# Remainders of expert weights one step behind their high parts, and a tile selection table made in pieces

## The chip, the core and the metric

One core of a Trainium2 chip. The metric is the device time of one execution in microseconds; three executions of the kernel before took 1018.54, 1019.76 and 1025.74 us (median 1019.76). Engines are named as in the profile: PE (TensorE), PEld (its weight load), DVE (VectorE), ACT (ScalarE), POOL (GpSimd), SP (SyncE). Each works through its own instructions in program order, and they wait for one another by semaphores.

## What is computed

Two adaLN layers over 8 batches of 256 tokens of width 256. Layer 0 is an attention of 32 heads and a gated feed-forward, layer 1 an attention and a mixture of 16 experts beside a shared expert. The stage that the change touches is that mixture:

```python
scores = jax.nn.softmax(x @ gate_w.T, axis=-1)
topk_w, topk_ids = lax.top_k(scores, 6)
topk_w = topk_w / (topk_w.sum(-1, keepdims=True) + 1e-20)
combine = jnp.einsum('tk,tke->te', topk_w, jax.nn.one_hot(topk_ids, 16))
# for each expert e:  acc = acc + combine[:, e, None] * swiglu(x, w13[e], w2[e])
out = acc + swiglu(x, sw13, sw2)          # the shared expert
```

## The kernel before

A product in float32 is made of three: a value is split into a high part, rounded to a 32-bit format that PE takes (a Copy on ACT), and the remainder, value less high part (a subtraction on DVE); high x high, high x low and low x high are summed. The same is done with the activations: `hT_ffn_high` by ACT, `hT_ffn_low` by DVE (L1603, the function `x_low`).

**Weights.** The 16 experts are 32 halves n of 608 columns (352 for gate and up, 256 for down), kept in `moe_weights` (`WALL`) as high and low; they lie in reverse order of the experts, so halves 9 to 0 are those of the five last experts, 11 to 15. `high_half(n)` (ACT, L1058) copies the high part, `low_half(n)` (DVE, L1420, for odd n also 64x256 elements by `down_both`, L288) waits for it and makes the remainder. Halves 10 to 31 are made in steps 6 to 27 of the loop below (`late_at`), halves 9 to 0 in steps 32 + `LAST_AT`. For one half both functions are called at the end of the same step. A lot of four halves comes by one DMA from SP (L603), each issued when the lot ahead of it has landed; halves 9 to 4 come by a DMA that ACT issues in step 22 (L1098, after the routed rows have all been sent), halves 3 to 0 by one in step 33 (L1102).

**The loop.** The four engines run the same loop over steps q. Steps 0 to 31 (`NSH` = 32) are the shared expert, two halves for each of 16 token tiles of 128 tokens; steps 32 to 142 are the 111 tiles (`NT`) of routed rows, tile i = q - 32. In step q
- PE transposes the rows of the tile two steps ahead (`xT`, L2131; in the shared steps every other one), multiplies by gate and up for step q+1 (`gate_up`, six matmuls, L2065), transposes back the hidden values of step q (L2095, L2097) and multiplies by down for step q-1 (L2117 to L2121); 15 matmuls in a tile;
- ACT does the high part of those rows (L1055), the tanh of q+1 (L1018), the high part of hid (L1032), the copy of y (L1047), a second copy of a part of hid, the doubling (L1025, it waits for the gating), work of the chains, and `high_half`;
- DVE does `x_low` (L1603), in the tiles the row's weight with the selection table (L1597, L1598), the gating of q+1 in two operations (L1394, then L1397 or L1401), `tile_low` (L1409 or L1411), work of the chains (`SH_DVE`), and `low_half`;
- POOL sends the routed rows of a batch to the experts' places with indirect DMAs (L711, twelve for a batch), and in the tiles adds each tile's y to sums in HBM (L794);
- SP loads the rows of the token tiles, lots of weights, and the rows of tiles (L635), and stores the shared y (L641 for the last three).

**Chains.** Between the steps stand parts of layer 1's attention and of the routing for batches 6 and 7. The order is written out by hand in `SH_PE`, `SH_DVE` and `SH_ACT`: at which step which part. Batch 7's places are ready in step 17 (L1479); the expert table follows in steps 17 and 18 (`tables`, L1490 on, and `tables2`).

**The selection table.** `tile_onehot` (`OH`, 111 tiles x 16 experts in bf16) is 1 where tile i belongs to expert e. It is made by three DVE operations over all 1776 elements: at or past an expert's start (L1518, step 19), at or past its end (L1520, step 21, into `OHT`, which lies in `tile_y`), and the difference (L1522, step 23).

## Time and profile before

| | us | share of the span |
|---|---|---|
| the profiled execution | 1019.37 | |
| its span | 1017.6 | |
| PE busy | 865.8 | 85% |
| DVE busy | 704.6 | 69% |
| ACT busy | 476.1 | 47% |
| POOL busy | 446.6 | 44% |

The span runs from the first to the last instruction. Attention and feed-forward of layer 0 fill it up to about 630 us; the shared steps run from there to about 736, the tiles to 979, the last sums to the end. A row of a timeline gives start and duration in us, the engine, the line, the operation with what it writes and reads, and in brackets the idle time of the engine before it with what ended it. Rows of one line that follow each other closely are merged, with their count behind an x.

### The profile page before, as it was taken

The page shows a single profiled execution, that of the slowest core. Times are in us where ns is not written, and L with a number is a line of the kernel's source. Part 1 is how long each engine was busy: PE and PEld are TensorE (multiplying, and loading weights), DVE is VectorE, ACT ScalarE, POOL GpSimd, SP SyncE. Part 2 cuts the span into 40 slices and gives each one's busy share as a digit, 9 for nine tenths or more (in the row PEclk, how much of TensorE's full clock was granted, in tenths as well). Part 3 has the DMA queues.
Part 4 walks back from the last instruction along what each step waited for, and adds up shares of the span by engine and source line. Part 5 has one row for each costly group of instructions (what it writes and reads, how often), then busy time and mean ns, then how long its engine had stood idle before and what let it go on. Part 6 is the DMA issues. An engine that isn't in the chain of part 4 may idle for free. (4 is left out here: it accounts for less than half of the span.)

```text
span 1017.6 us, 20846 instructions
## 1 busy us (share of the span) xinstructions
PE 865.8 (85%) x6418; PEld 695.8 (68%) x6418; DVE 704.6 (69%) x2203; ACT 476.1 (47%) x1259; POOL 446.6 (44%) x478
## 2 busy tenths in 40 slices
PE   0687879999999999999998978976789999999940
PEld 0333665766767768667676677876778999999940
DVE  0574573675866957958778576679777787777838
ACT  0223316334354273353443633654566667666730
POOL 0142105042244462553443545445046777777740
PEclk9975998989989899999999999998999999999975
DMA  9893390741911101110111022853466888888767
GB/s 356 301 342 91 125 304 8 252 139 52 310 42 41 37 29 36 59 36 29 37 41 38 23 70 76 275 187 111 145 145 116 146 143 145 142 146 136 136 126 257
DMA packets 72792, 133.03 MB, mean 131 GB/s; under 512 B 8144, under 2 KB 63056, under 8 KB 71264
## 3 DMA queue, kind: packets, MB, share of 16 engines
q1 hardware_dynamic: 45296, 57.39, 18.5%
q0 software_dynamic: 20592, 28.72, 15.7%
q10 hardware_dynamic: 6800, 45.60, 13.2%
q8 instruction: 57, 0.93, 0.4%
q14 instruction: 47, 0.39, 0.1%
HBM read 96.13 MB, written 77.51 MB: 171 GB/s over the span
## 5 line engine op out<-in xcount | busy, mean ns | idle before, releaser
L794 POOL DMA_INDIRECT ffn_sums<-tile_y,tile_index x111 | 171.9, 1549 | 97.1 <-DVE tile_index L1598 37.9
L2065 PE MATMUL psum<-moe_weights,hT_ffn_high 128*128 (+1 forms) x572 | 130.1, 350 | 18.8 <-DVE hT_ffn_low L1603 18.7
L1283 DVE TENSOR_REDUCE minus_max<-psum 128x2 f32<-128x512 f32 (+1 forms) x192 | 119.1, 683 | 14.0 <-PE psum L1906 7.1
L711 POOL DMA_INDIRECT expert_rows<-token_rows,places x96 | 98.3, 1024 | 52.2 <-DVE places L1479 26.7
L680 POOL TENSOR_TENSOR hid_low<-hid,hid_high 128x256 fp32r<-128x256 f32 x64 | 47.4, 740 | 143.3 <-ACT hid_high L847 143.2
L2065 PEld LDWEIGHTS psum<-moe_weights,hT_ffn_high 128*128 128x128 f32 x572 | 91.4, 194 | 22.5 <-issue 20.5
L1354 DVE COPY ctx_raw<-psum 128x256 f32<-128x256 f32 x64 | 27.1, 424 | 80.6 <-PE psum L1961 80.1
L1603 DVE TENSOR_TENSOR hT_ffn_low<-psum,hT_ffn_high 128x256 fp32r<-128x256 f32 x127 | 53.9, 424 | 33.3 <-ACT hT_ffn_high L1055 32.8
L1901 PE MATMUL psum<-mask_bf,ident_bf 128*128 128x256 bf16 (+1 forms) x192 | 49.2, 326 | 28.5 <-DVE minus_max L1283 19.1
L2065 PE MATMUL psum<-moe_weights,hT_ffn_low 128*128 (+1 forms) x286 | 70.9, 330 | 0.0
L1018 ACT ACTIVATE hid<-psum 128x176 f32<-128x176 f32 x143 | 45.2, 316 | 47.2 <-PE psum L2065 45.2
L1661 PE MATMUL psum<-hT_ffn_high,w_high 128*128 128x256 f32 x256 | 60.1, 319 | 2.4 <-ACT hT_ffn_high L834 1.8
L740 POOL TENSOR_SCALAR_AFFINE_SELECT probs<-probs 128x512 f32<-128x512 f32 x64 | 39.9, 645 | 47.5 <-ACT probs L986 31.2
L1032 ACT ACTIVATE hid_high<-psum 128x256 fp32r<-128x256 f32 x143 | 55.1, 385 | 7.9 <-PE psum L2097 7.0
L1394 DVE SCALAR_TENSOR_TENSOR hid<-hid,psum 128x176 f32<-128x176 f32 x143 | 48.0, 336 | 15.3 <-ACT hid L1018 4.4
L1047 ACT ACTIVATE tile_y<-psum 128x256 f32<-128x256 f32 x111 | 42.7, 385 | 30.9 <-PE psum L2121 30.7
L2131 PE MATMUL psum<-ident,tile_rows 128*128 128x128 f32 x254 | 49.8, 278 | 5.9 <-DMA tile_rows<-rows_kept 3.5
L1661 PE MATMUL psum<-hT_ffn_high,w_low 128*128 128x256 f32 x256 | 54.6, 297 | 0.0
L1901 PEld LDWEIGHTS psum<-mask_bf,ident_bf 128*128 128x128 bf16 x192 | 16.9, 99 | 54.9 <-DVE minus_max L1283 37.9
L1661 PE MATMUL psum<-hT_ffn_low,w_high 128*128 128x256 f32 x256 | 54.4, 297 | 0.0
L1025 ACT ACTIVATE hid<-hid 128x64 f32<-128x64 f32 x143 | 36.4, 254 | 38.5 <-DVE hid L1397 31.4
L2117 PE MATMUL psum<-moe_weights,hid_high 112*128 (+1 forms) x143 | 53.9, 377 | 0.3 <-DVE hid_low L1411 0.3
(279 smaller groups left out, 2487.0 us busy)
## 6 DMA issues: line engine op xcount, KB each, us to landing
expert_rows<-in_padrows ACTq DMA_DIRECT2D x8, 4608.0 KB, 24.9
tile_rows<-expert_rows SPq DMA_DIRECT2D x111, 144.0 KB
moe_raw<-in_moe SPq DMA_DIRECT2D x6, 1216.0 KB, 7.7
acc_rows<-ffn_sums SPq DMA_DIRECT2D x24, 256.0 KB, 6.3
ffn_sums<-in_padrows ACTq DMA_DIRECT2D x2, 2048.0 KB, 36.0
setup_area<-in_wmod SPq DMA_DIRECT2D x2, 1536.0 KB, 12.8
w_raw<-in_w SPq DMA_DIRECT2D x1, 2048.0 KB, 21.8
setup_area<-in_wo SPq DMA_DIRECT2D x1, 2048.0 KB, 9.2
```

What stands on the lines that cost most here:

```text
L680: po.tensor_tensor(HL[i][:, :], HB[i][:, :], HH[i][:, :].bitcast(F32), ALU.subtract)\
L711: po.indirect_dma_start(xs[:, :], bass.IndirectOffsetOnAxis(ap=IDX[par][:, tt, k:k + 1], axis=0), HR[:, par, tt, :], None).then_inc(sent[p ...
L794: po.indirect_dma_start(acc[i % SUMS][:, :], bass.IndirectOffsetOnAxis(ap=IX[:, i:i + 1], axis=0), YS[:, i % 4, :], None, compute_op=ALU.a ...
L1032: nc.scalar.activation(HH[q % 3][:, :], BK[h_bank(q)][:, 0:T], ACT.Copy, scale=0.5 if q < NSH else 1.0).then_inc(s["high"], 1)
L1283: dve.tensor_reduce(to, B_MAX[gg].rearrange("p (r t) -> p r t", r=REP if u == 0 else 2), AX.X, ALU.max, negate=True).then_inc(s["max_done" ...
L1394: dve.scalar_tensor_tensor(hid, hid, 1.0, bank[:, 0:INNER], ALU.add, ALU.mult).then_inc(s["act1"], 1)
L1603: dve.tensor_tensor(HFL[:, u % 2, :], BK[a_bank(u)][:, 0:D], HFH[:, u % 2, :].bitcast(F32), ALU.subtract)\
L1661: ins = mm(out, w[wi], m[mi], start=first, stop=last)
L1901: mm(bank, IDB[:, :], spread(mk, 1, heads), start=True, stop=False, skip_group_check=True)
L2065: ins = mm(out, x(k, xs_), w(k, ws), start=(n == 0), stop=(n == 5), skip_group_check=True)
L2117: mm(out, hi[0:A, 0:P], w(0, 0, A), start=first, stop=False, skip_group_check=True)
L2131: ins = nc.tensor.transpose(BK[a_bank(u)][:, k * P:(k + 1) * P], XT[:, u % 4, k * P:(k + 1) * P], ident)
```

## The change

Three things, all in the order of work on DVE and ACT:

1. `low_half` of halves 10 to 31 is called one step behind `high_half` (`late_at(q - 1)`).
2. Halves 9 to 0 are no longer made in steps 28 to 33 and 39 to 42. ACT's `high_half` now stands in tiles 2, 6, 18, 22, 34, 38, 50, 54, 66 and 70; DVE makes each remainder in two parts, columns 0 to 175 one tile later and the others (with the 64x256 part for odd n) two tiles later. PE waits for two more halves at tiles 15, 31, 47, 63 and 79.
3. The selection table is made in seven pieces of 16 tiles (the last of 15), each by the same three operations on 256 elements: piece 0 in steps 19, 20 and 21, pieces 1 to 6 in tiles 0 to 17. `OHT` lies in `wk1` instead of `tile_y`.

Nothing moves on PE, POOL and SP; their instructions are the same in the same order.

```diff
-            OHT = YS[:, :, :].rearrange("p a d -> p (a d)").bitcast(BF16)[:, 0:NT * EXP].rearrange(
-                "p (i e) -> p i e", e=EXP)
+            OHT = WK1[:, :, :].rearrange("p k n -> p (k n)").bitcast(BF16)[:, 0:EXP * EXP].rearrange("p (i e) -> p i e", e=EXP)
...
-                  19: [("from_start", B7)], 21: [("past_end", B7)], 23: [("onehot", B7)]}
+                  }
...
-        LAST_AT = [-4, -3, -2, -1, 0, 1, 7, 8, 9, 10]
-        LAST_USED = 15
+        LAST_AT = [2, 6, 18, 22, 34, 38, 50, 54, 66, 70]
+        LAST_USED = {15 + 16 * n: NLATE + 2 * n + 2 for n in range(5)}
+        OH_STEPS = {19: (0, 0), 20: (0, 1), 21: (0, 2)}
+        OH_STEPS.update({NSH + n: (1 + n // 3, n % 3) for n in range(18)})
...
-                        sp.wait_ge(s["onehot"], 1)
+                        sp.wait_ge(s["onehot"], (NT + EXP - 1) // EXP)
...
+                    act.wait_ge(ld_last, 16)
                     act.dma_start(RAW[0][:, :, 1, :], moe[:, 0:SHH, :]).then_inc(ld_last, 16)
...
-            def low_half(n):
+            def low_half(n, first=True, last=True):
 
-                lows[0] += 1
+                lows[0] += 1 if first else 0
                 dve.wait_ge(late_high, lows[0])
                 cols = WCOLS if n % 2 == 0 else WIDE
-                ins = dve.tensor_tensor(WALL[:, n, 1, 0:cols], raw_half(n)[:, 0:cols], WALL[:, n, 0, 0:cols].bitcast(F32),
+                lo, hi = 0 if first else WIDE // 2, cols if last else WIDE // 2
+                ins = dve.tensor_tensor(WALL[:, n, 1, lo:hi], raw_half(n)[:, lo:hi], WALL[:, n, 0, lo:hi].bitcast(F32),
                                         ALU.subtract)
-                if n % 2:
+                if last and n % 2:
                     ins = down_both(dve, n)
-                ins.then_inc(late_low, 1)
+                if last:
+                    ins.then_inc(late_low, 1)
...
+                lo, hi = EXP * piece, min(EXP * piece + EXP, NT)
+                part = OH[:, lo:hi, :]
+                past = OHT[:, 0:hi - lo, :]
...
                 if n == 0:
-                    st(dve, dve.tensor_tensor(OH[:, :, :], at, starts, ALU.is_ge))
+                    st(dve, dve.tensor_tensor(part, at, starts, ALU.is_ge))
                 if n == 1:
-                    st(dve, dve.tensor_tensor(OHT, at, ends, ALU.is_ge))
+                    st(dve, dve.tensor_tensor(past, at, ends, ALU.is_ge))
                 if n == 2:
-                    dve.tensor_tensor(OH[:, :, :], OH[:, :, :], OHT, ALU.subtract).then_inc(s["onehot"], 1)
-                    dve.wait_ge(s["onehot"], 1)
+                    dve.tensor_tensor(part, part, past, ALU.subtract).then_inc(s["onehot"], 1)
+                    dve.wait_ge(s["onehot"], piece + 1)
...
-                n = late_at(q)
+                if q in OH_STEPS:
+                    onehot(order, *OH_STEPS[q])
+                n = late_at(q - 1)
                 if n is not None:
                     low_half(n)
-                if q - NSH in LAST_AT:
-                    low_half(LATE_AT - 1 - LAST_AT.index(q - NSH))
+                for back in (1, 2):
+                    if q - NSH - back in LAST_AT:
+                        low_half(LATE_AT - 1 - LAST_AT.index(q - NSH - back), first=back == 1, last=back == 2)
...
-                if i == LAST_USED:
-                    pe.wait_ge(late_low, HALVES)
+                if i in LAST_USED:
+                    pe.wait_ge(late_low, LAST_USED[i])
```

On DVE, from step 19's table operation to step 21's, before:

```order
L1518 TENSOR_TENSOR tile_onehot<-route_tables,tile_ends 128x1776
L1420 TENSOR_TENSOR moe_weights<-moe_raw,moe_weights 128x352
L288 TENSOR_TENSOR moe_weights<-moe_raw,moe_weights 64x256
L1603 TENSOR_TENSOR hT_ffn_low<-psum,hT_ffn_high 128x256
L1394 SCALAR_TENSOR_TENSOR hid<-hid,psum 128x176
L1397 TENSOR_TENSOR hid<-hid,psum 128x176
L1409 SCALAR_TENSOR_TENSOR hid_low<-psum,hid_high 128x256
L1420 TENSOR_TENSOR moe_weights<-moe_raw,moe_weights 128x608
L1394 SCALAR_TENSOR_TENSOR hid<-hid,psum 128x176
L1397 TENSOR_TENSOR hid<-hid,psum 128x176
L1409 SCALAR_TENSOR_TENSOR hid_low<-psum,hid_high 128x256
L1520 TENSOR_TENSOR tile_y<-route_tables,tile_ends 128x1776
```

and now (a few lines of the kernel have moved: L1423 and L287 are the remainder, L1608 is `x_low`, L1396, L1399 and L1411 are gating and `tile_low`, L1525 and L1527 the table, `wk` is `OHT`), up to the end of step 21's `tile_low`:

```order
L1525 TENSOR_TENSOR tile_onehot<-route_tables,tile_ends 128x256
L1423 TENSOR_TENSOR moe_weights<-moe_raw,moe_weights 128x608
L1608 TENSOR_TENSOR hT_ffn_low<-psum,hT_ffn_high 128x256
L1396 SCALAR_TENSOR_TENSOR hid<-hid,psum 128x176
L1399 TENSOR_TENSOR hid<-hid,psum 128x176
L1411 SCALAR_TENSOR_TENSOR hid_low<-psum,hid_high 128x256
L1527 TENSOR_TENSOR wk<-route_tables,tile_ends 128x256
L1423 TENSOR_TENSOR moe_weights<-moe_raw,moe_weights 128x352
L287 TENSOR_TENSOR moe_weights<-moe_raw,moe_weights 64x256
L1396 SCALAR_TENSOR_TENSOR hid<-hid,psum 128x176
L1399 TENSOR_TENSOR hid<-hid,psum 128x176
L1411 SCALAR_TENSOR_TENSOR hid_low<-psum,hid_high 128x256
```

An operation of 128x1776 has become one of 128x256, step 20 has one too, and the remainder of step 19's half (128x608 and so on) stands a step later.

On DVE in the tiles, from tile 3's `tile_low` to the weight of a row in the next step, before:

```order
L1411 TENSOR_TENSOR hid_low<-psum,hid_high 128x256
L1603 TENSOR_TENSOR hT_ffn_low<-psum,hT_ffn_high 128x256
L1597 ISA tile_rows,route_tables<-tile_rows,tile_onehot 128x16
L1597 ISA route_tables 128x1
L1598 CAST tile_index<-tile_rows 128x1
```

and now:

```order
L1413 TENSOR_TENSOR hid_low<-psum,hid_high 128x256
L1525 TENSOR_TENSOR tile_onehot<-route_tables,tile_ends 128x256
L1423 TENSOR_TENSOR moe_weights<-moe_raw,moe_weights 128x176
L1608 TENSOR_TENSOR hT_ffn_low<-psum,hT_ffn_high 128x256
L1602 ISA tile_rows,route_tables<-tile_rows,tile_onehot 128x16
L1602 ISA route_tables 128x1
L1603 CAST tile_index<-tile_rows 128x1
```

Tile 3 had neither a table operation nor a remainder; it has one of each now.

## Rows read from the trace of the kernel before

**Rows 1.** The page of the profile: its first line.
```profile
span 1017.6 us, 20846 instructions
```

**Rows 2.** Busy time by stretch: stretch, us, PE, PEld, DVE, ACT, POOL, PEclk, DMA, GB/s.
```profile
633.00:673.50 40.50, 33.19 (x217) 31.10 (x217) 28.61 (x97) 22.52 (x73) 21.50 (x25) 0.92 0.82 264
673.50:736.00 62.50, 47.05 (x291) 43.25 (x289) 49.78 (x143) 34.10 (x102) 18.71 (x16) 0.90 0.39 129
736.00:775.00 39.00, 33.20 (x212) 28.38 (x213) 29.71 (x114) 24.85 (x77) 17.15 (x11) 1.00 0.60 127
775.00:970.00 195.00, 194.94 (x1409) 189.63 (x1408) 154.43 (x657) 135.04 (x470) 144.65 (x94) 1.00 0.81 141
```

**Rows 3.** The waits of 673.5 to 736: us in total, times, longest.
```profile
PE psum L2065 <- DVE hT_ffn_low L1603: 12.1, 7, 3.2
DVE moe_weights L1420 <- ACT moe_weights L1058: 8.4, 11, 1.8
```

**Rows 4.** The timeline of DVE, late shared steps: start us, us, what, idle before.
```profile
719.83 0.33 DVE L1394 SCALAR_TENSOR_TENSOR hid<-hid,psum 128x176 f32<-128x176 f32 x1
...
721.46 0.79 DVE L1420 TENSOR_TENSOR moe_weights<-moe_raw,moe_weights 128x608 fp32r<-128x608 f32 x1 [0.59 <-ACT moe_weights L1058]
...
723.80 0.53 DVE L1420 TENSOR_TENSOR moe_weights<-moe_raw,moe_weights 128x352 fp32r<-128x352 f32 x1 [0.59 <-ACT moe_weights L1058]
...
725.21 0.34 DVE L1394 SCALAR_TENSOR_TENSOR hid<-hid,psum 128x176 f32<-128x176 f32 x1
```

**Rows 5.** The timeline of PE, two late shared steps.
```profile
725.48 0.80 PE L2065 MATMUL psum<-moe_weights,hT_ffn_high 128*128 128x352 f32 x4
...
727.40 0.89 PE L2065 MATMUL psum<-moe_weights,hT_ffn_high 128*128 128x352 f32 x4
```

**Rows 6.** The waits of 775 to 970.
```profile
DVE hT_ffn_low L1603 <- ACT hT_ffn_high L1055: 28.2, 94, 0.6
```

**Rows 7.** The timeline of SP's queue: two of its loads of weights.
```profile
661.96 0.38 SPq L603 DMA_DIRECT2D moe_raw<-in_moe  x1
...
672.26 0.38 SPq L603 DMA_DIRECT2D moe_raw<-in_moe  x1
```

**Rows 8.** The timeline of PE: transposition of token tile 7.
```profile
673.14 0.69 PE L2131 MATMUL psum<-ident,tile_rows 128*128 128x128 f32 x2 [3.52 <-DMA tile_rows<-rows_kept]
```

**Rows 9.** The timeline of DVE: expert table (L1490, L1492), selection table.
```profile
695.04 0.42 DVE L1490 TENSOR_TENSOR tile_y<-psum,route_tables 128x256 f32<-128x256 f32 x1
695.50 0.42 DVE L1492 TENSOR_REDUCE tile_ends<-tile_y 128x16 f32<-128x256 f32 x1
...
702.80 2.00 DVE L1518 TENSOR_TENSOR tile_onehot<-route_tables,tile_ends 128x1776 bf16<-128x1776 f32 x1
...
709.45 2.00 DVE L1520 TENSOR_TENSOR tile_y<-route_tables,tile_ends 128x1776 bf16<-128x1776 f32 x1
...
717.39 1.07 DVE L1522 TENSOR_TENSOR tile_onehot<-tile_onehot,tile_y 128x1776 bf16<-128x1776 bf16 x1
```

**Rows 10.** The timeline of ACT: the tanh behind step 22's load.
```profile
716.08 0.32 ACT L1018 ACTIVATE hid<-psum 128x176 f32<-128x176 f32 x1 [1.67 <-DMA expert_rows<-token_rows,places]
```

**Rows 11.** The timeline of POOL: first, slow and last send of batch 7.
```profile
695.41 0.96 POOL L711 DMA_INDIRECT expert_rows<-token_rows,places  x1 [17.07 <-DVE places L1479]
...
703.07 2.56 POOL L711 DMA_INDIRECT expert_rows<-token_rows,places  x1 [0.30 <-issue]
...
709.73 2.56 POOL L711 DMA_INDIRECT expert_rows<-token_rows,places  x1 [0.30 <-issue]
712.59 0.96 POOL L711 DMA_INDIRECT expert_rows<-token_rows,places  x1 [0.30 <-issue]
```

**Rows 12.** The timeline of PE, tiles: rows of tile 4, tiles 9 and 13.
```profile
746.08 0.44 PE L2131 MATMUL psum<-ident,tile_rows 128*128 128x128 f32 x2 [1.59 <-DMA tile_rows<-expert_rows]
...
760.43 0.89 PE L2065 MATMUL psum<-moe_weights,hT_ffn_high 128*128 x4
...
772.26 0.91 PE L2065 MATMUL psum<-moe_weights,hT_ffn_high 128*128 x4 [0.39 <-DVE hT_ffn_low L1603]
```

More of the change, by code:

```diff
@@ L1510, in tables2, with onehot @@
                 dve.tensor_scalar(TAB[:, 1:2], TS[:, 3:4], float(EXP - 1), None, ALU.add).then_inc(s["tab_ready"], 1)
-            def onehot(st, n):
-                at = spread(RFL[:, 0:NT].rearrange("p (i a) -> p i a", a=1), 2, EXP)
-                ends, starts = (spread(TE[:, i:i + 1, :], 1, NT) for i in (1, 2))
+            def onehot(st, piece, n):
+                lo, hi = EXP * piece, min(EXP * piece + EXP, NT)
+                part = OH[:, lo:hi, :]
+                past = OHT[:, 0:hi - lo, :]
+                at = spread(RFL[:, lo:hi].rearrange("p (i a) -> p i a", a=1), 2, EXP)
+                ends, starts = (spread(TE[:, i:i + 1, :], 1, hi - lo) for i in (1, 2))
                 if n == 0:
-                    st(dve, dve.tensor_tensor(OH[:, :, :], at, starts, ALU.is_ge))
+                    st(dve, dve.tensor_tensor(part, at, starts, ALU.is_ge))
                 if n == 1:
-                    st(dve, dve.tensor_tensor(OHT, at, ends, ALU.is_ge))
+                    st(dve, dve.tensor_tensor(past, at, ends, ALU.is_ge))
                 if n == 2:
-                    dve.tensor_tensor(OH[:, :, :], OH[:, :, :], OHT, ALU.subtract).then_inc(s["onehot"], 1)
-                    dve.wait_ge(s["onehot"], 1)
+                    dve.tensor_tensor(part, part, past, ALU.subtract).then_inc(s["onehot"], 1)
+                    dve.wait_ge(s["onehot"], piece + 1)
             def chain(what, b):
@@ L1573, in chain @@
                     tables2(order)
-                if what in ("from_start", "past_end", "onehot"):
-                    onehot(order, ("from_start", "past_end", "onehot").index(what))
             start0(0)
```

## The prediction

> **What bounds the kernel now.** I read the span first, then the busy time by stretch, then what waits for what, then single rows. The span is 1017.6 us [rows 1]; the profiled execution took 1019.37 us, so 1.8 us lie around the span, and it stands 0.4 us under the median of the three runs (1019.76). The change touches nothing ahead of step 6 of the shared expert (about 656 us) and nothing behind the last tile. In the stretch of the tiles, 775 to 970 us, PE is busy all the time, 1409 matmuls at 15 a tile, so 93.9 tiles at 2.08 us each; nothing that DVE, ACT or POOL give up there shortens anything [rows 2]. What can be won lies before: from 673.5 to 736 us PE works 47.1 of 62.5 us, and from 736 to 775 us 33.2 of 39.0, a ceiling of 15.4 + 5.8 = 21.2 us. DVE is the engine with the least room there (49.8 busy and 8.4 waiting for ACT of the 62.5), and PE's largest wait is for DVE's hT_ffn_low, 12.1 us [rows 2, 3]. So DVE's program order sets the pace from 673.5 to 736 us, and each low half that waits for its high half holds back the x_low and the gating queued behind it, for which PE and then ACT wait.
>
> The clean case is the pair of steps from 719.83 to 725.21 us: 5.38 us, with two waits of 0.59 us in front of L1420 [rows 4]. Without them DVE would need 4.20 us. PE needs 1.92 us for a step without a transposition of rows [rows 5] and at most the tile's 2.08 us for one with it, so 4.0 us a pair. In the tiles DVE is busy 154.4 / 93.9 = 1.64 us of 2.08, so 0.44 us are free, and 0.30 us of that shows as the wait for ACT's x_high [rows 2, 6].
>
> **Up to 673 us: nothing.** Low halves of steps 6 to 11 wait too, but the stretch ends at a DMA. SP issues each lot of weights when the one ahead has landed, at 661.96 and 672.26 us [rows 7]; the rows of token tile 7 stand in the queue behind the first of them, and PE waits 3.52 us for them until 673.14 [rows 8]. If DVE is early, this wait is longer. I take 0; the other end is 2.5 us, the waits of this stretch before it.
>
> **Steps 12 to 16.** Of the eleven waits (8.4 us) in 673.5 to 736 us [rows 3] nine are of 0.59 us as in [rows 4], 5.3 us; the other 3.1 us belong to steps 12 and 13, where ACT has modulate2 and exp2 of batch 7 ahead of the high half. Taking DVE's wait away doesn't make ACT earlier, and the next tanh stands behind that high half on ACT as before. Bounds 0 and 3.1 us; near the lower end I take 0.6, and 0.6 for step 16, which is a clean wait: 1.2 us.
>
> **Steps 17 to 22.** DVE gives up two operations of 2.00 us and does three pieces instead. Of 128x256 elements one takes 0.42 us and the next begins 0.46 us after it; the bf16 one of 1776 elements takes 1.07 us, so a piece of it some 0.3 us [rows 9]. A piece of three is 1.2 us, and steps 20 and 22 lose a wait of 0.59 us each. That makes DVE earlier by 4.0 - 1.2 + 1.2 = 4.0 us by the end of step 22. But at step 22 ACT waits for the routed rows of batch 7 before it issues a load, 1.67 us until 716.08 [rows 10], and these are sent by POOL one after another from 695.41 us on: twelve sends at 0.96 + 0.30 = 1.26 us, except two that took 2.56 [rows 11]. Both began some 0.3 us into one of DVE's two 2.00 us operations and ended 0.8 us behind it [rows 9, 11], so the two cost 2 x 1.60 = 3.2 us. The sends are what bounds this part: without the long operations the last ends 3.2 us sooner, and more cannot be won. I take 3.2 us; if the sends stayed as they are it would be 0. The Trainium skill (SBUF — State Buffer, "Who interferes with whom") says that a VectorE instruction with two inputs in SBUF and a GpSimd instruction that reads SBUF exclude each other, the second waiting to the end of the first. By that rule these two sends waited as the rows show, and the same holds for every piece in the tiles, see the last rival.
>
> **Step 23** loses the third operation, 1.07 us [rows 9], in front of everything: 1.1 us.
>
> **Steps 24 to 29.** Three pairs like [rows 4]; What ACT does between one tanh and the next (high part, y, the doubling behind DVE's gating, the high half) has to fit into the same time. I take 4.3 us for a pair in place of 5.38: 3 x 1.05 = 3.1 us. Bounds: 3.9 us (PE's 4.0 a pair) and 0.
>
> **Entry to the tiles, steps 30 to 33.** Four low halves (0.79 us, or 0.53 + 0.42) and their waits leave steps 30 to 33, where steps took near 3 us against 2.1 without them: 0.9 us each for two steps. The next doesn't count: the row load of tile 4 is issued by SP only behind the store of the last shared result, which follows ACT's last shared y; PE waited 1.59 us for it until 746.08 [rows 12], and will wait some 2.5. So 1.8 us. The load of the last four weight halves, issued by ACT in step 33, competes with the rows of tiles 5 to 7 and can now start a little earlier: 0.5 us.
>
> **Steps 39 to 42.** Before, four low halves with 0.59 us of waiting each stood here; from 760.43 to 772.26 us four tiles took 11.83 us [rows 12]. They go to 2.2 us each, 8.8: 3.0 us. Bounds 0 and 3.5 (at 2.08 each).
>
> **What is put into the tiles.** Six pieces of 1.2 us over tiles 0 to 17, a mean of 0.41 us a tile against 0.44 free [rows 2, 9]: just hidden behind PE. The ten halves are each cut in two over two steps, two halves to 16 tiles. An element costs (2.00 - 0.42) / 1520 = 1.04 ns and an operation 0.15 us besides [rows 9], so 176 columns 0.34 us, 432 columns 0.60, and the 64x256 part 0.42. Only the halves of tiles 3, 4, 7 and 8 fall on one-hot pieces: 0.34 + 0.76 + 0.34 + 0.60 = 2.0 us with nothing free. Bounds 0 and 2.0; PE's wait for tile 4's rows covers a part, and I charge 0.8 us. ACT's high half comes once in four steps or more and is off the path. The cover is PE's; if it is gone, see the rival below.
>
> **Sum.** 1.2 + 3.2 + 1.1 + 3.1 + 1.8 + 0.5 + 3.0 - 0.8 = 13.1 us. 1019.4 - 13.1 = 1006.3; I predict 1006 us. Own range of this case 1002 to 1011.
>
> **Rivals.**
> - *ACT takes the wait over (23%).* With DVE free, the round through ACT (tanh, gate, double, high half) plus its wait for DVE sets 4.9 us a pair, not 4.3. Then the pairs give 1.4 us, steps 12 to 16 nothing, the entry 0.9, steps 39 to 42 2.2: 0 + 3.2 + 1.1 + 1.4 + 0.9 + 0.5 + 2.2 - 0.8 = 8.5 us, 1011 us. For it: ACT is busy 34 of 62.5 us only [rows 2], but nearly all of it in this one round. Against it: ACT's doubling now waits for DVE, not for PE.
> - *More than counted (10%).* The 2.5 us before 673 us count as well, steps 12 and 13 give 2.5, and PE, held at 0.90 mean granted clock in 673.5 to 736 us [rows 2] by its idle time, stays at 2.4 GHz and gains 1.5: 19.0 us, 1000 us.
> - *No change (4%).* The chain through the lots, POOL's sends unshortened, SP's load of tile 4 and the last y pins all that DVE gives: only steps 39 to 42 stay, less the charge: 1017 us.
> - *Slower: DVE becomes the bound of the tiles (5%).* The six pieces are 7.4 us and the ten halves, cut in two, 10.2 (8.6 whole, and ten times 0.15 for an operation's fixed part). If PE stood still for all of it, the loss is 17.6 us, against 13.1 + 0.8 won: 3.7 us slower, 1023. It decides once less than a fifth of these 17.6 us is hidden. Against it: 0.44 us free in each of 93.9 tiles [rows 2].
> - *POOL becomes the bound of the tiles.* POOL is busy 144.65 / 93.9 = 1.54 us a tile [rows 2], and the next can start 0.30 us later as in [rows 11], 1.84 of 2.08 us. If each of twelve 0.42 us pieces holds a scatter back in full, twelve tiles take 2.26 us: 12 x 0.18 = 2.2 us lost, less the lead of four y buffers that POOL may fall behind by. That gives 1008.5 us at most and lies in the range of the first case (its chance, some 8%, is in it). It is what the rule of the Trainium skill cited above would bring here.
>
> **How the numbers follow.** The first case has 58%. About 1% (10 us) is what a measurement of this kernel can tell from no change, so 1009.2 us is the border. Faster by over 1%: most of the first case (0.53), the one above it (0.10) and a fifth of ACT's (0.05): 0.68. Slower by over 1%: 0.03, the far part of the slower rival. Same: 0.29. The range of 1000 to 1013 us holds the first case, most of ACT's and half of the larger one: 0.58 + 0.20 + 0.05 = 0.83.
>
> **What would show it.** DVE's wait for ACT's high halves, 8.4 us in 11 waits, near zero; POOL's sends of batch 7 all at 0.96 us and ACT's wait at step 22 still there, 1 to 2 us; pairs of late shared steps at 4.3 us; PE's wait for the rows of tile 7 of the shared expert longer than 3.52 us and still ending at about 673; PE's wait for tile 4's rows 2 to 3 us; tiles 0 to 17 at 2.1 us but for the one with that wait; about 2.08 us after it, as before. Wrong would make it: DVE's pieces showing as PE's wait for hT_ffn_low in the tiles, or pairs near 4.9 us.

## The result, and the profile after

The kernel after took 1015.31 us (median of 13 runs, 1010.46 to 1020.40), the kernel before, in runs on the same chip, 1023.83 (13 runs, 1018.54 to 1027.43): ratio 0.9938, 95% interval 0.9915 to 0.9960 (the two medians alone give 0.9917, inside that interval). A second set gave 0.9904 (0.9868 to 0.9940). That is faster by 0.6 to 1.0%, where I forecast 1006 us and faster by over 1%; 1015.31 lies above my range of 1000 to 1013. An execution more than 1.5% above the fastest of its kernel counts as slow and is left out of the ratios, and one profile below, the first of run 13's kernel, is of such an execution.

The page of the kernel after, first lines:

```profile
span 1015.8 us, 20892 instructions
## 1 busy us (share of the span) xinstructions
PE 871.3 (86%) x6418; PEld 699.7 (69%) x6418; DVE 704.2 (69%) x2231; ACT 477.5 (47%) x1259; POOL 444.9 (44%) x478
```

Busy time by stretch, kernel after, columns as in [rows 2]:

```profile
633.00:673.50 40.50, 34.73 (x234) 32.66 (x234) 28.40 (x98) 21.43 (x69) 21.16 (x24) 0.92 0.73 233
673.50:736.00 62.50, 50.63 (x329) 46.71 (x328) 53.10 (x167) 36.73 (x113) 20.34 (x21) 0.92 0.46 154
736.00:775.00 39.00, 35.77 (x228) 32.58 (x227) 30.22 (x125) 24.02 (x78) 20.58 (x13) 0.91 0.66 138
775.00:970.00 195.00, 195.00 (x1394) 187.40 (x1393) 158.63 (x675) 138.35 (x472) 143.78 (x94) 1.00 0.81 139
```

Two things stand out. From 673.5 to 736 us PE makes 329 matmuls where it made 291 [rows 2]. And from 775 to 970 us PE is busy all 195 us, as before, but makes 1394 matmuls, not 1409: the same work goes slower behind a full bar, which the busy share hides. Records of a few matmuls can be missing from a trace, but the times below say the same.

To see where, I took for both kernels the time at which PE starts to transpose the rows of a tile (`xT`, one row of the PE timeline each; it stands two steps ahead of the tile's own step). The rows of the kernel after that bound the stretches up to tile 4, and the last one:

```profile
660.25 0.38 PE L2139 MATMUL psum<-ident,tile_rows 128*128 128x128 f32 x2
...
678.03 0.69 PE L2139 MATMUL psum<-ident,tile_rows 128*128 128x128 f32 x2 [2.07 <-DMA tile_rows<-rows_kept]
...
731.12 0.38 PE L2139 MATMUL psum<-ident,tile_rows 128*128 128x128 f32 x2
...
741.03 0.44 PE L2139 MATMUL psum<-ident,tile_rows 128*128 128x128 f32 x2 [1.72 <-DMA tile_rows<-expert_rows]
...
769.51 0.38 PE L2139 MATMUL psum<-ident,tile_rows 128*128 128x128 f32 x2
...
969.57 0.38 PE L2139 MATMUL psum<-ident,tile_rows 128*128 128x128 f32 x2
```

These are token tiles 4 and 7, and tiles 0, 4, 15 and 110 of the routed rows. The same rows of the kernel before begin at 652.15, 673.14 [rows 8], 732.60, 746.08 [rows 12], 774.59 and 972.11 us. Each kernel was profiled a second time, so each cell has two numbers (us):

| from xT to xT | steps | before | after | gain | forecast |
|---|---|---|---|---|---|
| start to token tile 4 | to 5 | 652.2, 659.5 | 660.3, 659.1 | none of the change's | 0 |
| token tile 4 to 7 | 6-11 | 21.0, 19.5 | 17.8, 19.4 | 1.6 | 0 |
| 7 to 14 | 12-25 | 49.8, 49.8 | 44.8, 43.1 | 5.9 | 6.5 |
| 14 to tile 0 | 26-29 | 9.7, 10.6 | 8.3, 8.4 | 1.8 | 2.1 |
| tile 0 to 4 | 30-33 | 13.5, 12.5 | 9.9, 10.6 | 2.7 | 1.8 |
| 4 to 8 | 34-37 | 10.0, 9.8 | 12.1, 11.9 | -2.1 | +0.5 |
| 8 to 15 | 38-44 | 18.5, 18.4 | 16.4, 16.4 | 2.1 | 3.0 |
| (charge for what DVE does in tiles) | | | | | -0.8 |
| token tile 4 to tile 15 | 6-44 | 122.4, 120.5 | 109.3, 109.7 | 12.0 | 13.1 |
| tile 15 to 110 | 45-139 | 197.5, 197.3 | 200.1, 200.1 | -2.6 | 0 |

In all 9.4 us, which lies between what the two ratios say (6.3 us, at most 8.7 by its interval, and 9.8 us). Three misses remain: a base that was too low, a loss of 2.6 us in tiles 15 to 110, and the loss of 2.1 us in tiles 4 to 8.

### The profile page after: what moved, and what is told of

Read it like the earlier page. It is cut to its first block and busy times, and to the rows that moved or that the text cites. A ratio compares the mean times of both kernels' runs of the same rounds, so it can differ in the third digit from the quotient of the medians.

```text
span 1015.8 us, 20892 instructions
## 1 busy us (share of the span) xinstructions
PE 871.3 (86%) x6418; PEld 699.7 (69%) x6418; DVE 704.2 (69%) x2231; ACT 477.5 (47%) x1259; POOL 444.9 (44%) x478
## 5 line engine op out<-in xcount | busy, mean ns | idle before, releaser
L2073 PEld LDWEIGHTS psum<-moe_weights,hT_ffn_high 128*128 128x128 f32 x572 | 92.1, 195 | 10.5 <-issue 8.0
L1608 DVE TENSOR_TENSOR hT_ffn_low<-psum,hT_ffn_high 128x256 fp32r<-128x256 f32 x127 | 53.8, 424 | 36.9 <-ACT hT_ffn_high L1056 35.9
L1396 DVE SCALAR_TENSOR_TENSOR hid<-hid,psum 128x176 f32<-128x176 f32 x143 | 47.9, 335 | 17.6 <-ACT hid L1019 10.6
L2139 PE MATMUL psum<-ident,tile_rows 128*128 128x128 f32 x254 | 49.8, 278 | 4.7 <-DMA tile_rows<-expert_rows 2.6
L1978 PE MATMUL psum<-q_stack,k_stack 26*128 26x512 f32 x128 | 47.5, 541 | 7.3 <-issue 5.2
```

What stands on the lines that cost most here:

```text
L1396: dve.scalar_tensor_tensor(hid, hid, 1.0, bank[:, 0:INNER], ALU.add, ALU.mult).then_inc(s["act1"], 1)
L1608: dve.tensor_tensor(HFL[:, u % 2, :], BK[a_bank(u)][:, 0:D], HFH[:, u % 2, :].bitcast(F32), ALU.subtract)\
L1978: ins = mm(out, KST[R, c, 0:P], QST[R, c, 2 * chunk:2 * chunk + 2, :], start=True, stop=True)
L2073: ins = mm(out, x(k, xs_), w(k, ws), start=(n == 0), stop=(n == 5), skip_group_check=True)
L2139: ins = nc.tensor.transpose(BK[a_bank(u)][:, k * P:(k + 1) * P], XT[:, u % 4, k * P:(k + 1) * P], ident)
```

## The experiments

Ratios are against the kernel before, run on the same chip in the same set, with the 95% interval; "stage" is token tile 4 to tile 15, "tail" tile 15 to 110, from one profile each. Runs 9 to 12 and the second one of 13 were made on two other chips than the rest. The two profiles of the kernel before differ by 2 us in the stage and by 0.2 in the tail.

**1 to 3. The parts alone.** The kernel before with only the one-step lag of halves 10 to 31:

```diff
-                n = late_at(q)
+                n = late_at(q - 1)
```

> The kernel before, with one part of the change: the remainders of halves 10 to 31 one step behind their high parts. Measured on the stretch from the transposition of token tile 4 to that of tile 15 (before 122.4 us, with the whole change 109.3) and from there to that of tile 110 (before 197.5, with the whole change 200.1). Theory A (POOL's sends of routed rows bound steps 17 to 22, ACT's wait there takes what DVE gives): the first stretch gets 3 to 5 us shorter, ACT's wait at step 22 grows above its 1.67 us, the two sends of 2.56 us stay. Theory B (DVE's order alone sets the pace, each wait taken away is won): 8 us shorter. Second stretch unchanged in both.

Measured: 0.9964 (0.9937 to 0.9991), stage 115.8, tail 197.3. Then the changed kernel with the old places of the last ten halves and no lag, that is the table in pieces alone:

> The kernel before, with one part of the change: the selection table in seven pieces, six of them in tiles 0 to 17. Theory A (the sends bound): no send of 2.56 us, first stretch 4 to 5 us shorter by steps 17 to 23, less about 1 us that the pieces cost in tiles 0 to 12, where remainders still stand beside them; 3 to 4 us in all. Theory B: the pieces are not hidden in the tiles and cost 5 us or more, so the first stretch is no shorter. Second stretch unchanged in both, but for the last pieces in tiles 15 to 17.

Measured: 0.9989 (0.9971 to 1.0007), stage 120.3, tail 197.0. And the last ten halves in the tiles alone, the table whole:

```diff
-        LAST_AT = [-4, -3, -2, -1, 0, 1, 7, 8, 9, 10]
+        LAST_AT = [2, 6, 18, 22, 34, 38, 50, 54, 66, 70]
```

> The kernel before, with one part of the change: halves 9 to 0 made in tiles 2 to 70, remainders in two parts, with the table and the lag of the other halves as before. Theory A (a half made within the tiles costs 0.3 to 0.4 us of PE's time, ten of them 3 to 4): first stretch 5 to 6 us shorter, second stretch 2 to 3 us longer, as with the whole change. Theory B (the second stretch grew with the whole change by something else, such as PE's pace in that execution): second stretch at 197.5 us.

Measured: 0.9979 (0.9954 to 1.0005), stage 117.8, tail 200.2. Against 121.5, the mean of the two profiles of before, the stage gains 5.7, 1.2 and 3.7 us: 10.6, near the 12.0 of all three. The lag gave more than theory A's 3 to 5 us and less than B's 8; the table gave less than the 3 to 4 us expected, and neither its stage nor the ratios of the second and third run can be told from no gain. The loss in the tail comes with the third part alone.

**4. The changed kernel again.**

> The changed kernel once more, word for word. In its first profile everything up to the transposition of token tile 4 came 8.1 us later than in the kernel before (660.25 against 652.15 us), where no instruction differs. Theory A (run to run): here that time lies anywhere between 650 and 662 us, and so for the three kernels beside it. Theory B (the changed program makes layer 0 slower): it is again near 660 us, and near 652 in the kernels with the old table and halves. In both the stretch from there to tile 15 is 109 to 110 us and from there to tile 110 is 200.

Measured: 0.9904 (0.9868 to 0.9940), the second columns of the table above. The stretches behind tile 4 repeat within 0.3 us, those ahead of it less well.

**5. The load of halves 3 to 0 twelve tiles later.** In the kernel before ACT issued it at 746.00 us, behind the loads of three tiles' rows that SP had issued from 742.95 on (tiles 4 to 6); in the kernel after it is issued at 739.77, behind only one of them (738.88), and the rows of tile 5 (740.03) and on run beside the weights. PE's timeline of the kernel after, the rows of tiles 4 to 7 and the gate and up behind tile 5's:

```profile
741.03 0.44 PE L2139 MATMUL psum<-ident,tile_rows 128*128 128x128 f32 x2 [1.72 <-DMA tile_rows<-expert_rows]
...
744.99 0.69 PE L2139 MATMUL psum<-ident,tile_rows 128*128 128x128 f32 x2 [0.90 <-DMA tile_rows<-expert_rows]
745.33 1.52 PE L2073 MATMUL psum<-moe_weights,hT_ffn_high 128*128 x4
...
748.73 0.63 PE L2139 MATMUL psum<-ident,tile_rows 128*128 128x128 f32 x2
749.01 1.14 PE L2073 MATMUL psum<-moe_weights,hT_ffn_high 128*128 x4
...
751.14 0.38 PE L2139 MATMUL psum<-ident,tile_rows 128*128 128x128 f32 x2
```

Its busy time, and that of the experiment, from 736 to 745 and 745 to 752 us (columns as in [rows 2]), then for the kernel after the 5 us ahead of tile 4's rows, two short stretches between its two waits, and tile 4 to tile 8:

```profile
736.00:745.00 9.00, 6.38 (x42) 5.54 (x40) 5.76 (x24) 4.83 (x16) 1.62 (x1) 0.87 0.55 179
745.00:752.00 7.00, 7.00 (x36) 6.91 (x37) 4.01 (x17) 3.43 (x12) 3.13 (x2) 0.67 0.62 145
736.03:741.03 5.00, 3.28 (x26) 3.03 (x25) 3.91 (x16) 2.85 (x10) 0.54 (x1) 1.00 0.25 64
741.03:742.60 1.57, 1.57 (x10) 1.31 (x10) 0.58 (x4) 0.50 (x2) 1.08 (x1) 1.00 0.85 245
742.60:744.09 1.49, 1.49 (x7) 1.15 (x6) 1.22 (x4) 0.59 (x2) 0.00 (x0) 0.54 0.98 370
741.03:753.15 12.12, 11.22 (x60) 10.52 (x61) 6.92 (x28) 6.19 (x19) 4.90 (x4) 0.72 0.76 204
```

with the load later (tile 4's rows come at 734.82 there, so the clock is to be compared and not the busy time):

```profile
736.00:745.00 9.00, 8.71 (x59) 7.51 (x58) 7.52 (x33) 6.21 (x19) 4.82 (x3) 1.00 0.66 126
745.00:752.00 7.00, 6.91 (x45) 5.67 (x44) 5.51 (x26) 4.90 (x16) 4.56 (x3) 1.00 0.74 123
```

```diff
-                if q == NSH + 1:
+                if q == NSH + 14:
```

> The changed kernel with ACT's load of halves 3 to 0 issued in step 46 instead of 33. Theory A (this load, which now starts before the rows of tiles 5 to 7 are asked for, holds them back, and PE's clock falls behind the two waits): the stretch from the transposition of tile 4 to that of tile 8, 12.1 and 11.9 us with the whole change and 10.0 before, is 8.5 to 9 us; PE's mean granted clock there is 1.00; the wait for tile 4's rows (1.7 us) stays. Theory B (the wait for tile 4 alone makes the clock fall): still 11 us or more.

Measured: 0.9916 (0.9885 to 0.9948), stage 106.0, tail 201.1; tiles 4 to 8 in 9.04 us, not 12.1. In the kernel after the granted clock stood at 0.67 of full speed over 745 to 752 us, so at the lower level (1.2 GHz, half of the full 2.4) for part of it, and four matmuls took 1.52 us in place of 0.89. It had fallen about 1.6 us behind the first wait (1.00 up to 742.60, then 0.54), so ahead of the second, which began at 744.09. With the load later the wait for tile 5's rows is gone, and the clock is 1.00 throughout. The wait for tile 4's rows stays, 1.67 us, so it isn't the load's. The tail took 1 us more than in the kernel after.

Is the low clock the load's doing too? Run 7 below has the load where the kernel after has it, the same first wait and a longer second one, and keeps the full clock, with PE as busy ahead of the first wait (3.28 of 5.00 us in both). Its rows of tiles 4 and 5, the 5 us ahead of them, and tile 4 to tile 8:

```profile
741.42 0.44 PE L2139 MATMUL psum<-ident,tile_rows 128*128 128x128 f32 x2 [1.72 <-DMA tile_rows<-expert_rows]
...
745.30 0.44 PE L2139 MATMUL psum<-ident,tile_rows 128*128 128x128 f32 x2 [1.35 <-DMA tile_rows<-expert_rows]
```

```profile
736.42:741.42 5.00, 3.28 (x25) 3.03 (x24) 3.91 (x16) 2.82 (x10) 0.54 (x1) 1.00 0.25 66
741.42:751.66 10.24, 8.89 (x60) 8.12 (x61) 6.79 (x28) 6.16 (x19) 4.89 (x4) 1.00 0.85 236
```

So the two costs can be told apart. With both waits and the full clock (runs 6, 7 and 10) tiles 4 to 8 take 10.2 to 10.5 us, so the wait for tile 5 costs 1.2 to 1.5 us of the 9.04 without it; with the low clock besides, 11.9 to 12.4, another 1.4 to 2.2 (both profiles of the kernel after, runs 3, 8, 9 and 11). And the low clock needs no early load: the last profile of run 13 has it (0.82 from tile 4 to tile 8, 9.66 us) behind a single wait of 1.73 us, where run 12, with the same instructions up to there, keeps 1.00 behind one of 1.67. What decides whether the clock falls behind the wait for tile 4 stays open.

**6. ACT's high half in two parts** (columns 0 to 175 at tile a, the rest at a+1), each at the place of the whole one, right ahead of the rows' high part:

> The changed kernel with ACT's high halves 9 to 0 in two parts as well, 176 columns in tile 2 and so on, the other 432 a tile later. Theory A (the stretch from tile 15 to 110 grew from 197.5 to 200.1 us because ACT's 0.7 us copy delays the high part of the rows two tiles ahead and with it DVE's x_low): 198 to 198.7 us. Theory B (DVE's remainders cost it): 200 us as before. Before tile 15 little changes.

Measured: 0.9924 (0.9895 to 0.9953), stage 110.5, tail 199.8. In the kernel after each half has one long tile (2.3 to 2.6 us); here two or three are a little long. The tail is the same within 0.3 us, and theory A, as put there, expected 198 to 198.7: cutting the copy without moving it gives nothing. The stage is no better than in the kernel after because token tiles 4 to 7 took 20.95 us in this profile.

**7. ACT's wait for the sends four steps later** (`q == NSH - 10` to `q == NSH - 6`).

> The changed kernel with ACT's load of halves 9 to 4, and the wait for POOL's sends in front of it, in step 26 instead of 22. Theory A (the sends bound steps 17 to 22 through this wait, 2.6 us with the whole change): no such wait; the stretch from token tile 7 to tile 0 is 2 to 2.5 us shorter than with the whole change (53.1 us after the change, 59.5 before). Theory B (DVE's order bounds these steps too): shorter by under 0.5 us.

Measured: 0.9925 (0.9887 to 0.9963), stage 107.1, tail 200.2. In the kernel after ACT waits ahead of the tanh of step 23:

```profile
718.10 0.32 ACT L1019 ACTIVATE hid<-psum 128x176 f32<-128x176 f32 x1 [2.63 <-DMA expert_rows<-token_rows,places]
```

That wait is gone in the experiment (token tiles 12 to 14 in 8.89 us, not 11.54), but ACT's load is now issued at 723.49, ahead of SP's first tile rows at 724.63, and PE waits for them, in the experiment's timeline:

```profile
731.45 0.44 PE L2139 MATMUL psum<-ident,tile_rows 128*128 128x128 f32 x2 [2.42 <-DMA tile_rows<-expert_rows]
```

Token tile 14 to tile 0 takes 10.91 us in place of 8.33: what one wait gives the next takes. In the kernel before ACT's wait for the sends is not there in every execution: its second profile has 0.18 us in front of the same tanh, where the first has 1.67 [rows 10].

**8. The whole remainder one tile behind** instead of in two parts one and two behind.

> The changed kernel with the remainders of halves 9 to 0 whole, one tile behind the high half. Theory A (ACT's copy is what costs in the tiles): the stretch from tile 15 to 110 stays at 200.1 us, within 0.5. Theory B (DVE's work costs it, and cutting it is what keeps the cost low): 201.5 us or more.

Measured: 0.9948 (0.9918 to 0.9978), stage 108.5, tail 202.2, so the cut in two is worth 2.1 us of the tail, as theory B of this run had it: DVE's work is not free either when it comes whole.

**What one half costs.** The kernel after around the high half that stands in tile 18; ACT, then DVE, then PE:

```profile
782.99 0.70 ACT L1059 ACTIVATE moe_weights<-moe_raw 128x608 fp32r<-128x608 f32 x1
783.59 0.37 ACT L1056 ACTIVATE hT_ffn_high<-psum 128x256 fp32r<-128x256 f32 x1
```

```profile
782.64 0.42 DVE L1413 TENSOR_TENSOR hid_low<-psum,hid_high 128x256 fp32r<-128x256 f32 x1
784.00 0.42 DVE L1608 TENSOR_TENSOR hT_ffn_low<-psum,hT_ffn_high 128x256 fp32r<-128x256 f32 x1 [0.94 <-ACT hT_ffn_high L1056]
...
785.51 0.33 DVE L1423 TENSOR_TENSOR moe_weights<-moe_raw,moe_weights 128x176 fp32r<-128x176 f32 x1
```

```profile
784.41 0.38 PE L2139 MATMUL psum<-ident,tile_rows 128*128 128x128 f32 x2
784.67 0.91 PE L2073 MATMUL psum<-moe_weights,hT_ffn_high 128*128 x4
...
785.82 0.30 PE L2103 MATMUL psum<-ident,hid 128*128 128x128 f32 x1
...
786.85 0.38 PE L2139 MATMUL psum<-ident,tile_rows 128*128 128x128 f32 x2
```

The 0.70 us copy stands ahead of the rows' high part, DVE waits 0.94 us for that where the mean is 0.30 [rows 6], gating comes late, and from one tile's rows to the next PE takes 2.44 us (784.41 to 786.85), where 2.08 is the mean. The remainder itself comes later, at 785.51. This makes theory A (ACT's copy costs) against theory D (DVE has no room for the remainder). Three runs tell them apart.

**9. The copy moved** behind the rows' high part, in three parts over three tiles, remainders one and three tiles behind:

```diff
+                for back in (0, 1, 2):
+                    if q - NSH - back in LAST_AT:
+                        n = LATE_AT - 1 - LAST_AT.index(q - NSH - back)
+                        act.wait_ge(ld_last, 16 if n >= SHH else 32)
+                        high_half(n, back)
```

> The changed kernel with ACT's high part of the last ten halves cut into three parts (columns 0 to 175, 176 to 391, 392 to 607) over three tiles, each part behind the high part of the rows of the tile two steps ahead instead of ahead of the next step's; DVE's remainder in the same two parts, one and three tiles behind. Theory A (each half costs tiles 15 to 110 some 0.3 us because ACT's copy of 0.70 us stands ahead of hT_ffn_high, so DVE's hT_ffn_low and PE's gate_up come late): the stretch from tile 15 to tile 110 goes from 200.1 us to 197.3 to 198. Theory D (DVE's remainder is what has no room, whatever ACT does): it stays at 199.5 to 200.5. Up to tile 15 no difference beyond 0.5 us. By A the ratio to the kernel before is some 0.989, by D 0.992.

Measured: 0.9882 (0.9833 to 0.9930), tail 197.45, as before the change; stage 111.7, 2 us longer than in the kernel after, with waits of 2.01 and 2.05 us for the rows of tiles 4 and 5. ACT's timeline there:

```profile
781.48 0.37 ACT L1056 ACTIVATE hT_ffn_high<-psum 128x256 fp32r<-128x256 f32 x1
781.74 0.34 ACT L1060 ACTIVATE moe_weights<-moe_raw 128x176 fp32r<-128x176 f32 x1
```

**10. The copy made twice** (DVE waits for the second).

> The changed kernel with ACT's high part of each of the last ten halves made twice, one copy behind the other, DVE waiting for the second. Theory A (ACT's copy is what costs): each of the eight halves in tiles 18 to 70 costs up to 0.7 us more, so tiles 15 to 110 go from 200.1 to 203 to 206 us. Theory D (DVE's remainder is what costs, the copy is hidden): 200 to 201 us.

Measured: 1.0019 (0.9985 to 1.0053), stage 107.9, tail 207.45: 7.4 us more for eight copies behind tile 15, 0.92 each. That is more than the 0.7 us of a copy and above theory A's 203 to 206; the second copy also waits for the first to end. In its timeline of DVE the row behind the copies, with its wait:

```profile
782.21 0.42 DVE L1615 TENSOR_TENSOR hT_ffn_low<-psum,hT_ffn_high 128x256 fp32r<-128x256 f32 x1 [1.69 <-ACT hT_ffn_high L1056]
```

**11. The remainder in quarters**, none over 0.42 us, one to four tiles behind; the copy as in the kernel after.

> The changed kernel with DVE's remainder of the last ten halves in three or four parts of at most 0.42 us over the three or four tiles behind the high part, instead of 0.34 and 0.60 (or 0.34 + 0.42) in two; ACT's copy as in the changed kernel. Theory D (DVE's remainder costs where it is over the 0.44 us that DVE has free in a tile): no part is over it any more, and tiles 15 to 110 go from 200.1 to 197.5 to 198. Theory A (ACT's copy costs): 200 as before, and the long step stays the one at the copy.

Measured: 0.9934 (0.9906 to 0.9963), stage 109.8, tail 200.4, unchanged. With 9 and 10 that decides for A: what costs is a copy ahead of the rows' high part. D is not empty (run 8 lost 2.1 us with a whole remainder), but at the changed kernel's cut finer pieces gain nothing. Run 9 both moved the copy and cut it in three; run 6 shows that a cut alone, in two, doesn't help, but a whole copy behind the rows' high part was not run.

**12. A better kernel: the moved copy, and the last ten halves loaded one by one by SP,** each behind a tile's rows, with no load and no wait left on ACT:

```diff
+                if i in LAST_LOAD:
...
+                        sp.wait_ge(ld_last, 16 * (LATE_AT - 1 - n))
+                    sp.dma_start(raw_half(n), moe[:, n, :]).then_inc(ld_last, 16)
```

> The changed kernel with the three-part copies behind the rows' high part (as in the run with the copy in the gap), and with the last ten halves loaded one by one by SP, each behind the rows of a tile (8, 11, 17, 21 and so on) instead of by ACT in two loads of six and four halves in steps 22 and 33; their high parts stand in tiles 8, 11, 18, 22, 34, 38, 50, 54, 66 and 70. Gone are ACT's wait at step 22 (2.6 us in the changed kernel; taken alone it gave 2.65 us and lost them again to the load that then stood ahead of tile 0's rows), PE's waits of 1.7 and 0.9 us for the rows of tiles 6 and 8 and the low granted clock behind them. By theory A: steps 12 to 14 of the row transpositions 8.9 us, tile 4 to 8 9.0 us, tiles 15 to 110 197.5 us; 2.6 + 2.9 + 2.5 = 8 us less than the changed kernel from token tile 4 to tile 110, ratio to the kernel before 0.983. By theory D 5.5 us less, 0.986. If loads one by one hold up the tiles' rows on SP's queue instead, the stretch from tile 15 on gets longer by the waits in front of the transpositions, and the ratio stays at 0.99 or above.

(The tiles whose rows PE waited for are 4 and 5, not 6 and 8 as this text has it, and it gives the wait for tile 4 to the load too, which run 5 denies.) Measured: 0.9855 (0.9815 to 0.9896), stage 101.0; but tail 200.1. PE's timeline:

```profile
766.96 0.90 PE L2076 MATMUL psum<-moe_weights,hT_ffn_high 128*128 x4 [1.34 <-DVE moe_weights L1426]
```

PE waits for the second half's last remainder, which I had put three tiles behind tile 11. Tiles 4 to 8 take 8.54 us here.

**13. The first two halves one tile sooner** (`LAST_AT` and `LAST_LOAD` begin with 7, 10).

> The kernel with copies in three parts and the last ten halves loaded one by one, with the first two halves one tile sooner (tiles 7 and 10, loads behind the rows of these tiles). In the run before this PE waited 1.34 us at 766.96 for the second half's remainder, whose last part stood three tiles behind tile 11, and tiles 15 to 110 took 200.06 us against the 197.45 of the copies alone. If that lateness is the whole of it, tiles 15 to 110 take 197.5 to 198 us, and the ratio to the kernel before goes from 0.9855 to 0.983. If the loads one by one hold up rows or the copies, it stays at 200 us.

Measured: 0.9819 (0.9787 to 0.9850), the lowest ratio, though its interval meets that of run 12. The same kernel once more, for its profile:

> The best kernel so far once more (copies in three parts, last ten halves loaded one by one, the first two in tiles 7 and 10), for a profile of an undisturbed run. If the late remainder was all that the version before it lost behind tile 15, tiles 15 to 110 take 197.5 to 198 us, token tile 4 to tile 15 some 101 us, and the ratio to the kernel before is 0.979 to 0.985 again; if loads one by one hold up rows, tiles 15 to 110 take 200 us.

Measured: 0.9865 (0.9785 to 0.9945), stage 102.9, tail 197.9. The wait is gone, and the tail is that of the kernel before within 0.6 us. Of the 1.9 us that the stage takes above run 12's, 1.1 stand in tiles 4 to 8, with the low clock.

**14. The lag in steps 6 to 11 alone,** on the kernel before.

```diff
-                n = late_at(q)
-                if n is not None:
-                    low_half(n)
+                for n in ([late_at(q - 1)] if q <= 12 else []) + ([late_at(q)] if q >= 12 else []):
+                    if n is not None:
+                        low_half(n)
```

> The kernel before with the remainder one step behind the high part in steps 6 to 11 alone; step 12 makes two remainders, and from step 13 on it is as before. In the profiles so far the stretch from token tile 4's to token tile 7's transposition took 20.2 to 21.0 us where the remainder stood in the same step (3 kernels) and 16.3 to 21.0, mean 18.7, where it stood a step behind (11). Theory L (the lag itself shortens the steps, and with them the issue of the lots of weights that pace this stretch): 18.9 us here, then 35 to 36 us from tile 7 to 12 as before, and 1.5 to 2 us off the whole. Theory N (as I forecast: the stretch is set by the weights' DMA whatever DVE does, and the difference comes from where else a run is slow): 20.5 to 21 us and nothing off the whole.

Measured: 0.9974 (0.9960 to 0.9989), 2.7 us; token tiles 4 to 7 in 17.3 us, stage 118.2.

**15. The kernel before again.**

> The kernel before, unchanged, profiled once more: how far its stretches repeat. Expected: token tile 4's transposition anywhere from 652 to 661 us, 122 us from there to tile 15 and 197.5 us from tile 15 to 110, each within 1.5 us; token tiles 4 to 7 at 20 to 21 us under both theories of the run beside it. If that last stretch comes at 19 or less, theory L has no ground left.

Measured: 1.0006 (0.9986 to 1.0025), the second numbers for before in the table. Token tiles 4 to 7 took 19.5 us. Over the four profiles without the lag the mean is 20.3 us (19.5 to 21.0), over 13 with it 18.5 (16.3 to 21.0; the first profile of run 13 not among them). One profile tells little here; the timed ratio of run 14 leaves zero out, so the lag does give some 2 us there.

## Why the prediction was wrong, point by point

- **The base.** The sum, "1019.4 - 13.1 = 1006.3", starts from 1019.37 us, a profiled execution that stood, as I wrote, near the median of three runs. In the sets with more runs the median of the same kernel was 1023.83, 1024.53, 1024.31 and 1024.08 us, and 1020.47 and 1019.42 on the two other chips. The profiled execution reached token tile 4 at 652.15 us, a second profile at 659.53, and the kernel after, with the same instructions up to there, at 660.25 and 659.07. So 4.5 us (1023.83 less 1019.37) of the 9.3 between 1006 and 1015.31 are this step's: the gain was taken from an execution faster than the typical one of that chip.
- **"Up to 673 us: nothing"** failed: 1.6 us in the table, 2.7 (1.1 to 4.1) in run 14. "the stretch ends at a DMA" is so (PE still waits, 2.07 us at 678.03), but the DMA is no fixed time. SP issues its lots at 661.07, 667.55 and 676.75 us in the kernel after, two gaps of 15.7 us together, and at 655.14, 661.96 and 672.26 in the kernel before, 17.1. In the second profile of before the two gaps are 15.6 us, so what of the lag makes the stretch shorter stays open.
- **Steps 12 to 25**, 6.5 us forecast with the first of the three late pairs, 5.9 measured. The parts alone (runs 1 and 2) gave 3.2 us there for the lag, for which the forecast had about 2.3, and 2.3 for the table, for which it had 4.3; with one profile each that split is rough. The sends went nearly as forecast: eleven at 0.96 to 1.04 us and one at 1.43, as the kernel after has them, with the remainder on DVE beside the long one:

```profile
700.30 0.96 POOL L712 DMA_INDIRECT expert_rows<-token_rows,places  x1 [15.66 <-DVE places L1483]
...
713.03 1.43 POOL L712 DMA_INDIRECT expert_rows<-token_rows,places  x1 [0.30 <-issue]
714.76 0.96 POOL L712 DMA_INDIRECT expert_rows<-token_rows,places  x1 [0.30 <-issue]
```

```profile
712.83 0.79 DVE L1423 TENSOR_TENSOR moe_weights<-moe_raw,moe_weights 128x608 fp32r<-128x608 f32 x1
```

  From first start to last end that is 15.42 us, 2.7 less than the 18.14 of [rows 11]; I had 3.2. The rest of the gap is this one send and the second profile of before, where the twelve took 17.2 us. With the table whole (run 1) two sends still took 2.60 and 1.85 us. By the Trainium skill (SBUF — State Buffer, "Who interferes with whom") a GpSimd instruction that reads SBUF waits out a VectorE one with two inputs in SBUF. The trace agrees for these sends: the one of 1.43 us began 0.20 us into the remainder at 712.83 and ended 0.84 behind its end, as the two of 2.56 us did behind the table's operations. It is not every overlap, though: the send at 710.50 us began 0.07 ahead of the remainder at 710.57 and took 0.96. The POOL rival, which that rule could bring, did not come: from tile 0 to tile 15 and from 775 to 970 us none of the waits of the kernel after for another engine is one for POOL. (In the slower rival the six pieces are 7.2 us at the 1.2 us used elsewhere, not 7.4; that changes nothing.)
- **Late pairs** at 4.3 us: borne out. DVE's timeline of the kernel after, to set beside [rows 4]:

```profile
722.62 0.34 DVE L1396 SCALAR_TENSOR_TENSOR hid<-hid,psum 128x176 f32<-128x176 f32 x1
...
726.80 0.34 DVE L1396 SCALAR_TENSOR_TENSOR hid<-hid,psum 128x176 f32<-128x176 f32 x1
```

  4.18 us for the pair, in place of 5.38, and no wait for ACT's high half among the larger waits of the stretch. The rival in which ACT takes the wait over (4.9) did not happen.
- **The entry**: 2.7 for 1.8. But the load of the last four halves that "can now start a little earlier: 0.5 us" had the wrong sign: it came ahead of the rows of tiles 5 to 7, PE waited for those of tile 5, and tiles 4 to 8 lost 2.1 us. That is 2.6 us off this term. Only a part is the load's: at full clock (runs 6, 7 and 10) these tiles take 10.2 to 10.5 us against 9.9 before, a loss of some 0.5; the rest is the low clock, which the sum had no term for.
- **Steps 39 to 42** and the charge of 0.8: 3.0 forecast, 2.1 measured over tiles 8 to 15; near what the two terms say together.
- **"ACT's high half comes once in four steps or more and is off the path"** failed: it is ahead of the rows' high part on ACT, and eight of them cost 2.6 us in the tail, 0.33 each (runs 9 to 11). I had counted DVE's free 0.44 us and named the wait for ACT's x_high as slack; it was where the path passes.

The sum up to tile 15 came out at 12.0 for 13.1 partly by luck: misses of opposite sign cancelled (1.6 us ahead of token tile 7 and 0.9 at the entry against 2.6 in tiles 4 to 8). With the base (4.5), the tail (2.6) and the stage (1.1) 8.2 of the 9.3 us are named; the last 1.1 is within what the medians scatter. The charge of 0.8 us for the pieces and remainders, and the forecast that the tiles behind 15 stay at 2.08 us, went by DVE's free time; the tiles were lost by ACT's order instead.

## What to carry to other kernels

Add a gain to the median of many executions, not to the one that was profiled; where a part that nobody changes differs by 7 us between two profiles, three timings don't give a base. When work is moved "into free time" of an engine, look at what stands behind it in that engine's order: a wait of DVE for ACT of 0.3 us a step meant that ACT's next instruction was already on the path, and the same copy behind it, in thirds, cost nothing. Every load that an earlier step releases earlier has to be set against the loads it will now meet. And where a profile shows a low clock, look at the other profiles of the same stretch before giving it a cause: here the same instructions ahead of it led to the low clock in one execution and not in another.

## What was not expected of the hardware

The same instructions reached token tile 4 at 652.15 and 659.53 us in two executions of one kernel. In the 13 runs of the kernel after the time goes with PE's mean granted clock: 1010.46 us at 0.932, 1020.40 us at 0.919. And behind a wait of PE of 1.72 us for rows, with PE busy 3.28 of the 5 us that ended with it, the granted clock fell to the lower level in the kernel after, for about 7 us, and stayed at 1.00 in run 7, where the wait and the busy time were the same. What decides it is not shown.
